# Neighbour products in two halves of a bank: 256 instead of 512 columns each

**Profile.** How to read it: one execution, slowest core, us unless ns; L and a number is a source line. 1 busy time by engine, 2 the same in 40 slices (tenths; PEclk the granted TensorE clock), 3 DMA queues, 4 the chain that set the end, 5 groups by cost and what they waited for, 6 DMA issues and landing times.

```text
span 317.4 us, 5065 instructions
## 1 busy us (share of the span) xinstructions
PE 310.8 (98%) x1973; PEld 283.0 (89%) x1973; DVE 255.4 (80%) x336; ACT 176.0 (55%) x261; POOL 102.2 (32%) x98
## 2 busy tenths in 40 slices
PE   8999999999999999999999999999999999999996
PEld 7999999999899877888888898889888888889885
DVE  3997998998799997999977776777677777777674
ACT  4659359439729844664668446644565446544630
POOL 2032202201326403354334433453335433443330
PEclk9999999999999999999999999999999999999999
DMA  7999968997981200000030000000000000000113
GB/s 241 287 320 237 273 185 207 205 251 203 294 166 25 50 19 0 2 0 0 2 66 3 1 0 2 0 2 0 2 0 0 0 2 0 2 0 3 67 66 133
DMA packets 17952, 26.31 MB, mean 83 GB/s; under 512 B 9722, under 2 KB 11002, under 8 KB 17928
## 3 DMA queue, kind: packets, MB, share of 16 engines
q1 hardware_dynamic: 15992, 20.46, 21.1%
q0 software_dynamic: 1936, 5.53, 10.1%
HBM read 20.98 MB, written 2.10 MB: 73 GB/s over the span
## 4 chain that ended last, share of the span: by engine, by line
PE 73%; ACT 10%; DMA 8%; DVE 4%; issue 3%; SPq 2%; DVEq 0%
PE wide L527 37%; PE wide L500 17%; PE wide L516 9%; PE wide L384 8%; DMA raw<-in_ctx_dram 5%; DMA w_raw<-in_fside_BxSxS_dram 3%; ACT g_high L621 2%; ACT nbr L672 2%; SPq L282 2%; ACT gram L656 1%; ACT adj L678 1%; DVE gram L832 1%; DVE g_low L785 1%; ACT g_low L641 1%; ACT relu L700 1%
## 5 line engine op out<-in xcount | busy, mean ns | idle before, releaser
L356 POOL TENSOR_TENSOR r_low<-relu,r_high 128x512 fp32r<-128x512 f32 x64 | 82.6, 1311 | 126.6 <-ACT r_high L703 126.4
L527 PE MATMUL wide<-adj,y_lo 128*128 128x512 f32 (+1 forms) x260 | 102.1, 394 | 0.0
L527 PE MATMUL wide<-adj,y_hi 128*128 128x512 f32 (+1 forms) x260 | 101.1, 390 | 0.7 <-DVE y_lo L878 0.7
L711 ACT CAST y_hi<-wide 128x1024 fp32r<-128x1024 f32 x32 | 32.5, 1015 | 86.0 <-PE wide L500 83.0
L871 DVE TENSOR_TENSOR y_rest<-wide,y_hi 128x1024 f32<-128x1024 f32 x32 | 39.2, 1223 | 25.6 <-ACT y_hi L711 25.5
L886 DVE SCALAR_TENSOR_TENSOR state<-wide,state 128x512 f32<-128x512 f32 (+1 forms) x65 | 44.1, 678 | 19.2 <-PE wide L527 19.1
L527 PEld LDWEIGHTS wide<-adj,y_lo 128*128 128x128 f32 x260 | 48.9, 188 | 9.4 <-issue 0.2
L527 PEld LDWEIGHTS wide<-adj,y_hi 128*128 128x128 f32 x260 | 48.9, 188 | 9.0 <-issue 1.1
L703 ACT ACTIVATE r_high<-relu 128x512 fp32r<-128x512 f32 x64 | 40.5, 633 | 2.0
L809 DVE SCALAR_TENSOR_TENSOR r_mixed<-r_low,r_high 128x1024 fp32r<-128x1024 f32 x32 | 40.9, 1278 | 0.0
L700 ACT ACTIVATE relu<-state 128x512 f32<-128x512 f32 x64 | 40.1, 626 | 0.0
(11 more groups left out here) (74 smaller groups left out, 291.0 us busy)
## 6 DMA issues: line engine op xcount, KB each, us to landing
raw<-in_ctx_dram SPq DMA_DIRECT2D x23, 512.0 KB, 6.1
g_low<-in_ctx_dram POOLq DMA_DIRECT2D x9, 512.0 KB, 8.4
state<-in_x_dram SPq DMA_DIRECT2D x4, 512.0 KB, 9.3
out_dram<-state SPq DMA_DIRECT2D x3, 512.0 KB, 2.8
w_raw<-in_fside_BxSxS_dram SPq DMA_DIRECT2D x1, 1024.0 KB, 8.4
rest_raw<-in_ctx_dram SPq DMA_DIRECT2D x4, 130.0 KB
raw<-in_ctx_dram SPq DMA_DIRECT2D x2, 256.0 KB, 3.1
rest_both<-rest_parts POOLq DMA_DIRECT2D x4, 128.0 KB, 5.5
```

The lines of the kernel that those rows point to most:

```text
L356: nc.gpsimd.tensor_tensor(r_low[:, n % 3, h, :], relu[:, h, :], r_high[:, n % 3, h, :].bitcast(fp32), ALU.subtract).then_inc(r_low_ready, 1)
L527: mm = nc.tensor.matmul(bank[to][:, cols], part[:, s % 2, q, h * P:(h + 1) * P], adj[:, b, q, cols], start=(q == 0 and part is y_hi), stop ...
L711: nc.scalar.copy(y_hi[:, s % 2, :, :], wide[main_at(s)][:, :].rearrange("p (q o) -> p q o", q=NB))\
```

**Starting point.**

| | before |
|---|---|
| median of 3 runs | 319.38 us (317.91 to 319.6) |
| the profiled execution's own time | 319.58 us |
| its span in the trace | 317.4 us |
| TensorE matmul busy | 310.8 us (98%), 1973 matmuls |
| TensorE weight load busy | 283.0 us (89%), 1973 loads |
| VectorE busy | 255.4 us (80%) |
| ScalarE busy | 176.0 us (55%) |
| share of L527 in the chain that ended last | 37% |

**Task.**

```python
def layer(xyz, points, w_center, w_neighbor):      # K = 8, NUM_BLOCKS = 4
    idx = _knn_indices(xyz, K)                     # 8 nearest of the 512 points
    idx_t = jnp.transpose(idx, (0, 2, 1))[:, None, :, :]
    for i in range(NUM_BLOCKS):
        shortcut = points
        p = _lrelu(points)                         # slope 0.01
        g = _group_point(p, idx_t)                 # the 8 neighbours of each point
        c = jnp.einsum('oi,bin->bon', w_center[i], p)
        gn = jnp.einsum('oi,bikn->bokn', w_neighbor[i], g)
        points = (c + gn.sum(axis=2)) / (K + 1.0) + shortcut
    return points
```

**Change tried.** Each sum over eight products of 512 columns becomes two sums over eight products of 256 columns, first the left half of the bank, then the right half. The weights (`y_hi` and `y_lo` blocks) are loaded again for the right half. The start flag is set on the first product of the bank and the stop flag on the last one; the signal to VectorE still follows the whole bank. The last step's second half, which stood in two pieces of 256 columns before, stays as it is. The wait for `y_lo` stands ahead of the same first product.

```diff
             def out_step(s, b, pieces):
 
                 for n, (h, cols, to) in pieces:
-                    for q in range(NB):
-                        if n == 0 and q == 0:
-                            pe.wait_ge(y_lo_ready, s + 1)
-                        for part in (y_hi, y_lo):
-                            mm = nc.tensor.matmul(bank[to][:, cols], part[:, s % 2, q, h * P:(h + 1) * P],
-                                                  adj[:, b, q, cols], start=(q == 0 and part is y_hi),
-                                                  stop=(q == NB - 1 and part is y_lo))
+                    if n == 0:
+                        pe.wait_ge(y_lo_ready, s + 1)
+
+                    for first in range(cols.start, cols.stop, N // 2):
+                        half = slice(first, first + N // 2)
+                        for q in range(NB):
+                            for part in (y_hi, y_lo):
+                                mm = nc.tensor.matmul(bank[to][:, half], part[:, s % 2, q, h * P:(h + 1) * P],
+                                                      adj[:, b, q, half],
+                                                      start=(first == cols.start and q == 0 and part is y_hi),
+                                                      stop=(half.stop == cols.stop and q == NB - 1 and part is y_lo))
                     mm.then_inc(out_done, 1)
```

**Predicted.** The prediction took TensorE's back-to-back products to bound the kernel: 504 splits at 4.5 ns give 2.3 us less, a little of it perhaps lost early, so 319.4 - 2.2 = 317.2 us, range 316.2 to 318.9 us.

**Outcome.** Change in run time: -0.82%.

The ratio of the changed kernel to the kernel before is 0.9918, with a 95% interval of 0.9889 to 0.9947: 319.6 us x 0.9918 = 317.0 us, 2.6 us less. The ratio leaves out executions that lie more than 1.5% above the fastest of their kernel, which of the changed kernel are most, the profiled one among them. By the median of all 23 the changed kernel takes 2.7 us more, not less, so the table has both sides.

What follows compares the result with a forecast made beforehand.

Steps and rivals of the forecast that it cites:

- What bounds the kernel: Mid-steps, TensorE's products run one behind the other while VectorE waits for them, so their start-to-start times add up.
- The price of a pair: Per split neighbour product, two 256-column halves take 228 ns against 232.5 ns whole; 504 times 4.5 ns is 2.3 us less.
- Nothing else moves: In the steps, the 504 added weight loads stay hidden, signals to VectorE keep their place, and nothing else moves.
- The way to the slower side: In the steps' short products, one in eight of 504 new weight loads sticks out 74 ns: 4.7 us more, 321.8 us.
- The chance of 0.08: Whole kernel: slower by over 0.5%, against 0.68 for faster by over 0.5% and 0.24 for within 0.5%.

**Why the prediction held for the ratio, and which step of it missed.**

**What bounds the kernel: right.** The prediction said that TensorE's products stand one behind the other, and that what they take from start to start adds up. In every trace the chain of waits behind the last transposes is nothing but products up to VectorE's last update, and the time of the steps follows their interval: 190.3 us from the last transposes to the end at 113 ns, 197.6 us at 118 ns, 193.5 us for the kernel before.

**The price of a pair: right in sign, its size too small.** The prediction took 232.5 ns for a product of 512 columns and 114 ns for one of 256, a gain of 4.5 ns for each of 504 products, 2.3 us in all. An execution of the changed kernel in 316.33 us, the one traced of the lower group of times (8 of 23, 314.47 to 318.37 us), ran sixteen short products in 1.81 us, 113 ns each, also where the kernel before has 1.82 us. A step fell from 6.45 to 6.35 us, and the time from the last transposes to the end by 193.5 - 190.3 = 3.2 us. This is the main cause of the 0.8% (2.6 us of 319.6 us): two products of 256 columns are 226 ns where one of 512 is 232.5 ns. A kernel that split only half of the neighbour products had steps of 6.40 us, half of the gain. The gain is thus no saving of work: there are more weight loads and the same columns.

The Trainium skill, page "TensorE: Matmul & The Clock Gate", section "Wait — 56ns, not 53.3ns?", gives the interval of matmuls back to back at the full clock as columns ÷ 2.4 GHz and about 2.5 ns; by this, as an estimate, two products of 256 columns would take 2.5 ns more than one of 512 and the change would cost 504 x 2.5 ns = 1.3 us. The trace differs: with a weight load for each product the intervals are 232.5 ns at 512 columns and 113 or 118 ns at 256, at a granted clock of 1.00. At 113 ns the sign is the other; at 118 ns sixteen products in 1.88 us are 235 ns a pair, some 3 ns more than one long product, near the page's rule.

**Nothing else moves: this step failed.** The prediction said that the new weight loads are hidden as in the 256-column runs of the kernel before, and that nothing else moves; but the interval of every short product can move. The prediction read the 114 ns of those runs as the property of a 256-column product. That is near the faster of two paces that a row of such products can keep, 113 and 118 ns. The kernel before came to the faster one behind 512-column products: it took 1.89 us for sixteen short ones ahead of the first long ones behind the last wait, and 0.91 us for eight behind them. The change takes the long ones away. Of 28 executions 17 lie in the upper group of times, 321.16 to 326.45 us. Two of these were traced, and in both the row stays at 118 ns from the last wait to the end; that the other 15 do too is inferred from their times. Not only the split products: all 56 of a step, 24 of them untouched by the change, take some 4.5 ns more, so a step is 6.60 us and the steps are 4.1 us longer than before. With step 3 alone left at 512 columns the row changed from 1.89 us to 1.81 us for sixteen at that step, and the four executions took 314.0 to 318.83 us. With step 16 alone left so, it changed at step 16, behind the second eight long products. With step 16 at 256 columns, but the two halves behind each other with the same weights, it didn't change. Each of these three was traced in one execution.

**The way to the slower side: near, but priced otherwise.** The prediction named the right place, short products with no longer ones between them, but as weight loads that stick out, one in eight of the 504 new ones by 74 ns, giving 321.8 us. Times of 321.16 to 326.45 us did come. No single load sticks out in the trace, though; every product of the row comes some 4.5 ns later behind the one before it than at the faster pace. The chance of 0.08 was too small for something that befell more than half of the executions. That the forecast agrees with the ratio is in part luck: the ratio counts the lower group alone, and the median of all 23 executions, 322.28 us, lies above the forecast range of 316.2 to 318.9 us.

Why there are two paces stays open; no run here separated the load from the product. It can be argued that a weight load takes nearly as long as the interval of a 256-column product, so that the two can stand in each other's way, while behind a 512-column product the load has time to spare. The second pair of transposes of the distances, 128 columns with a weight load each, takes 0.22 us for two, 110 ns each, though it streams half the columns. The section "LDWEIGHTS (loading the stationary operand)" of the same page of the Trainium skill gives a load as columns ÷ 1.2, by which 128 columns would be 107 ns, an estimate; the 110 ns of the transposes lie near it. But the transposes are plain float32 and the split products float32r. The product of the squares, plain float32 too, takes 0.87 us for two records of 512 columns, 435 ns each, and a quarter of that is 109 ns. So the 110 ns may be the price of the columns, and don't show a floor of the load.

**What to carry to other kernels.**

Take a product's price from the row in which it will stand: an interval that was read between longer products may be held by them, and a change that removes the longer ones everywhere removes what held it. When a change leaves a kernel with one kind of product only, look for two groups among its times before trusting a median or a single trace, and read the chain of waits of one execution of each. Long products kept in one early step, or in half of each step, left this row at its faster pace in the one trace of each, and all 14 executions of these two kernels stayed below 319 us.

**What the hardware showed that was not expected.**

A row of 256-column float32r products, each with its own weight load, kept one of two intervals, 113 or 118 ns, over some 190 us and more than 1,500 products, at a granted clock of 1.00 and without a recorded wait. In every trace where neighbour products of 512 columns stood in a row at 118 ns, the short ones behind them came to 113 ns, behind eight long ones or behind the second eight; a change the other way was seen behind the transposes, where TensorE starts after a wait. Behind the plain float32 product of the squares, 512 columns too, the pace changed both ways: in the seven traces with short products behind it, five times from 118 to 113 ns and twice from 113 to 118 ns. In two traced executions the row also found the faster interval by itself within its first products behind a wait, once behind the transposes and once earlier.
